# Turning z in the expert stage: two whole-array transposes in place of four half-array products

**Trace summary.** The page is one execution under the profiler, slowest core; times in us unless marked ns, Lnnn a source line. Parts: engine busy times, 40 slices in busy tenths (PEclk is TensorE's granted clock), DMA queues, the critical chain, the costliest instruction groups (busy, mean ns, idle before and its releaser), DMA issues. The chain is left out here.

```text
span 1361.6 us, 36390 instructions
## 1 busy us (share of the span) xinstructions
PE 1147.1 (84%) x11847; PEld 1085.4 (80%) x11847; DVE 790.5 (58%) x2533; ACT 681.3 (50%) x1524; POOL 388.8 (29%) x358
## 2 busy tenths in 40 slices
PE   1398994466489999999998499992999999999998
PEld 1398994244389899898997499992999999999998
DVE  3278977873833635436346367775556555655554
ACT  3265661255642233233233256652667777777775
POOL 6777200000100302103003025555123333333332
PEclk9698997675899999999999799995999999999999
DMA  8766512103511334234233789972111111111110
GB/s 198 180 97 141 120 37 60 34 1 113 228 28 35 74 90 101 62 97 103 68 93 85 221 258 293 301 233 84 35 42 43 44 45 42 45 43 44 46 44 21
DMA packets 166865, 133.72 MB, mean 98 GB/s; under 512 B 78101, under 2 KB 156044, under 8 KB 165488
## 3 DMA queue, kind: packets, MB, share of 16 engines
q1 hardware_dynamic: 152800, 112.22, 30.5%
q0 software_dynamic: 10384, 17.49, 4.2%
q10 hardware_dynamic: 3600, 3.01, 0.8%
HBM read 89.97 MB, written 43.53 MB: 98 GB/s over the span
## 5 line engine op out<-in xcount | busy, mean ns | idle before, releaser
L2127 POOL DMA_INDIRECT out_dram<-ob,oi x89 | 125.7, 1412 | 288.5 <-DVE ob L2181 283.0
L2237 PE MATMUL ph<-zt,wc 64*128 64x128 f32 x3204 | 198.0, 275 | 3.0 <-ACT zt L2139 1.4
L2237 PEld LDWEIGHTS ph<-zt,wc 64*128 64x128 f32 x3204 | 192.0, 189 | 6.9 <-issue 3.5
L2229 PE MATMUL py<-w2c,ht 64*128 64x192 f32 x2136 | 194.2, 327 | 2.1 <-DVE yb L2179 2.0
L1494 PE MATMUL pa<-wi,xn 96*85 96x96 f32 (+1 forms) x2048 | 185.5, 246 | 2.5 <-POOL mc L1346 2.5
L1494 PEld LDWEIGHTS pa<-wi,xn 96*85 96x85 f32 (+1 forms) x2048 | 180.4, 155 | 3.4 <-POOL mc L1346 2.8
L2152 ACT ACTIVATE ht<-ph,bc 128x128 f32<-128x128 f32 x534 | 156.5, 371 | 48.7 <-PE ph L2237 48.7
L2229 PEld LDWEIGHTS py<-w2c,ht 64*128 64x128 f32 x2136 | 172.6, 187 | 2.7 <-issue 1.3
L346 PE MATMUL ps_y<-wg,xt 128*112 128x192 f32 x672 | 125.8, 340 | 28.8 <-DVE yg L436 28.8
L1357 POOL TENSOR_TENSOR bd<-rr,mc 128x656 f32<-128x656 f32 x48 | 61.5, 1282 | 290.0 <-PE pb L1512 171.2
L1368 DVE COPY x<-pa 85x384 f32<-85x384 f32 x100 | 55.4, 554 | 145.6 <-PE pa L1494 144.1
(11 more groups left out here) (319 smaller groups left out, 1879.8 us busy)
## 6 DMA issues: line engine op xcount, KB each, us to landing
y<-yd SPq DMA_DIRECT2D x41, 384.0 KB, 5.1
gp<-kd SPq DMA_DIRECT2D x48, 246.0 KB, 2.8
xr<-xs SPq DMA_DIRECT2D x89, 98.0 KB, 1.9
yd<-yt SPq DMA_DIRECT2D x56, 144.0 KB, 1.9
hb<-h SPq DMA_DIRECT2D x41, 192.0 KB, 5.9
yd<-yt SPq DMA_DIRECT2D x40, 192.0 KB, 2.1
xg<-in_x SPq DMA_DIRECT2D x48, 112.0 KB
xg<-in_x SPq DMA_DIRECT2D x16, 294.0 KB
```

The source lines that it names most:

```text
L2127: pool.indirect_dma_start(out, bass.IndirectOffsetOnAxis(ap=oi[j][:, 0:1], axis=0), ob[j][:], None, bounds_check=bound, oob_is_err=False). ...
L2229: m = pe.matmul(py[h][:], ht[j][r, k, :], w2c[j % 2][r, k, :], start=(k == 0), stop=(k == FC - 1))
L2237: return pe.matmul(ph[c % 4][:, c // 4, :], wc[j][r, f:f + 128], zt[j][r, part, :], start=start, stop=stop, skip_group_check=True)
```

**Timings so far.**

| what | value |
|---|---|
| median of 3 runs | 1359.56 us (1353.19 to 1361.03) |
| profiled execution, span | 1361.6 us |
| expert stage on TensorE | from 951.4 us to the end |
| TensorE busy, 1200 to 1300 us | 100.00 us |
| ScalarE, VectorE busy, 1200 to 1300 us | 72.25, 59.81 us |
| mean step, turns at 1022.12 to 1342.69 us (72 tiles) | 4.45 us |
| ob to ob on VectorE where its loop jumps (1155.34 to 1159.97 us) | 4.63 us |
| ob to ob in VectorE's unrolled end (1338.18 to 1342.30 us) | 4.12 us |
| granted clock in the stage after 1000 us | 1.00 |

**Task.**

```python
def _L0_ffn_ref(x, Ws, bs, W1, b1, W2, b2):      # x is layernorm(h)
    B, S, D, F, E = (4, 512, 192, 768, 8)
    xt = x.reshape(-1, d)
    logits = xt @ Ws + bs
    probs = jax.nn.softmax(logits, axis=-1)
    routes = jnp.argmax(probs, axis=-1)
    prob_max = jnp.max(probs, axis=-1)
    h = jax.nn.gelu(jnp.einsum('td,edf->etf', xt, W1) + b1[:, None, :], approximate=False)
    y = jnp.einsum('etf,efd->etd', h, W2) + b2[:, None, :]
    out = jnp.take_along_axis(y, routes[None, :, None], axis=0)[0]
    return (out * prob_max[:, None]).reshape(b, s, d)

h = h + _L0_ffn_ref(_layernorm(h, axis=-1), ...)
```

**Modification.** The turn of `z` by four products with quarters of the identity (two halves of 64 rows, each for two column blocks, into two banks) becomes two transposes over all 128 rows into one bank; the copy to `zt` and the counts of the semaphore `turned` follow.

```diff
-        pz = ctx.enter_context(nc.psum_tensor("pz7", [128, 2, 512], F32))[:, :, 0:D - KR].rearrange(
-            "p h (k t) -> p h k t", k=2)
+        pz = bank(nc, ctx, "pz7", [128, 2, 128])
@@ scalar, take
-                act.wait_ge(turned, 2 * i + 6)
+                act.wait_ge(turned, i + 3)
                 act.wait_ge(hid, 10 * i + 10)
-                act.activation(zt[j][:, :, :].rearrange("p k (h t) -> p h k t", h=2), pz[:, :, :, :], ACT.Copy
+                act.activation(zt[j][:, :, :], pz[:], ACT.Copy
                                ).then_inc(zt_ok, 1)
@@ vector, normal
-                dve.wait_ge(turned, 2 * i + 2)
+                dve.wait_ge(turned, i + 1)
@@ tensor, turn
                 for k in range(2):
-                    for h in range(2):
-                        r = slice(h * KR, (h + 1) * KR)
-                        t = pe.matmul(pz[:, h, k, :], z[j][r, k * KT:(k + 1) * KT], ident[r, r],
-                                      start=True, stop=True, skip_group_check=True)
-                        if k == 1:
-                            t.then_inc(turned, 1)
+                    t = pe.transpose(pz[:, k, :], z[j][:, k * KT:(k + 1) * KT], ident[:])
+                t.then_inc(turned, 1)
@@ tensor, before the first turn
-            pe.sem_inc(turned, 4)
+            pe.sem_inc(turned, 2)
```

**After the run.** Change in run time: +0.46%.

| | before | after |
|---|---|---|
| median | 1360.51 us (12 runs) | 1368.40 us (12 runs, 1365.39 to 1370.41) |
| profiled execution, span | 1361.6 us | 1367.5 us |
| start of the first turn of the expert stage to start of the last | 951.4 to 1347.1, 395.7 us | 952.1 to 1353.0, 400.9 us |
| mean step in the middle of the stage, ob to ob | 4.45 us | 4.52 us |
| slowest and fastest such step | 4.65, 4.28 us | 4.65, 4.36 us |

The ratio of after to before is 1.0046, with a 95% interval of 1.0032 to 1.0061: the kernel is slower by about half a per cent. (The quotient of the two medians is 1.0058, also inside the interval; in the table of the experiments, too, the ratios are those on record with their intervals and not the quotients of medians.) The mean steps are those of VectorE's timeline between 1020 and 1300 us (1021.80 to 1297.83 before, 62 steps; 1022.09 to 1297.71 after, 61).

The account below looks back on a forecast made before the run. The prediction took VectorE's loop through xr, at nearly TensorE's pace, to bound the expert stage; slack of at most 0.05 us a tile plus 0.9 us on the last five gave 1 to 4 us saved, so 1357.5 us, within 1351 to 1363.

Parts of the forecast that it names:

- the price of the new turn: Expert stage, TensorE: two whole-array transposes take 0.22 us for the old turn's 0.39, saving 0.17 us a tile.
- The rival: Expert stage, TensorE: shape changes drain it twice a tile, 0.15 us each; turn 0.52, period 4.53, 1367 us; no own chance.
- The second loop: Expert stage, VectorE: ob frees xr, load, z, yb, next ob; about 4.40 us on average against the stage's 4.45.
- a slack of at most 0.05 us a tile: Expert stage: what is left to save between TensorE's and VectorE's loops, at most 0.05 us a tile.
- 0.9 us at the end: Last five tiles of the expert stage, VectorE's unrolled code with a period of 4.12 us: 0.17 times 5 is 0.9.

**Why the prediction was wrong.**

The prediction was 1357.5 us, within 1351 to 1363, and a change within 1% as by far the likeliest. The kernel took 1368.4 us, 0.5% slower: that it would stay within 1% was foreseen, the sign and the size were not.

**The step that failed: the price of the new turn.** The prediction had TensorE go from four half-array products at 0.39 us to two whole-array transposes at 0.22 us, and save 0.17 us a tile. The 0.22 is half of what four transposes take in the projection stage, among neighbours that are not half-array products; the change from one shape to the other was put at nothing. Here both neighbours are half-array products. The main cause of the slower time is that TensorE changes between half-array and whole-array work twice a tile, and this costs about 0.3 us: the step of 4.53 us is 4.01 for the two products, 0.22 for the transposes and 0.30 left over. The 0.22 in this sum is still the price from the projection stage, but three measurements agree on the rest. Moving one of the two transposes apart from the other, with no work added, lengthened the step by 0.34 us (1397.1 us). A whole-array product of 8 columns cost 0.29 us more than a pair of half-array products over the same rows and columns (steps of 4.92 and 4.63 us). And with VectorE's work shortened in both kernels, the turn as four half-array transposes, 0.12 us, gives a step of 4.13, and the turn as two whole-array transposes 4.53: of these 0.40 us, 0.10 are the difference of 0.22 and 0.12, and 0.30 remain. The new turn so cost 0.52 us in place of 0.22. Half of the 0.30 lies on the two neighbours and half in the turn itself, which takes 0.37 us and not 0.22.

The Trainium skill, on the page "TensorEngine Tiling (Array Packing)", section "Key Properties", says that changing the tiling mode, and not just the tile, drains TensorE. It gives no figure. The trace agrees: in the changed kernel the product ahead of the turn goes from 2.01 to 2.10 us and the one behind it from 2.01 to 2.06, with their instructions unchanged. That what TensorE does in this time is to empty is the page's word. What the traces show is that the weights are no longer loaded ahead: in the kernel before, the first weight load of the turn starts 0.11 us and that of the second product 0.06 us before the first product that uses it, and in the changed kernel both start together with it. How much of the 0.30 us this makes is not shown.

**The rival came true.** The prediction named this mechanism as the strongest way to a slower kernel, with 0.15 us each way, a turn of 0.52, a step of 4.53 and 1367 us. Measured were 0.30 for the pair, 4.53 us and 1368.4. The mechanism was seen; the 0.15 us had no row behind it, and that it came out to the hundredth is luck. It was given a small chance because no row of the kernel before puts whole-array work beside half-array work in this stage. That absence was a reason to leave the price open; it was taken as a price of zero.

**The transposes are not slow.** Four of them in halves take 0.12 us where four products took 0.39, and moving one whole-array transpose away from the other, with the same two still in the kernel, cost 0.34 us more. Two plain products over the whole array, in place of the two transposes, brought the step to 4.80 us and the time to 1390.8.

**The second loop was there.** The prediction held that VectorE's loop sets the pace beside TensorE, so that a saving on TensorE would not arrive. In that loop the finished tile `ob` frees an input buffer, the next rows are loaded into it, VectorE normalises them to `z`, adds up a tile in `yb` and finishes the next `ob`. That was right. With the turn left out of the kernel before, TensorE had 0.39 us less to do and the kernel took 1357.1 us, 0.3% less. The four half-array transposes alone, 0.27 us less, gave 1359.7 us, no difference. Only with a copy of 0.15 us and the read of the expert's number moved out of that loop, 0.29 us in all, did the saving arrive: 1336.1 us with the half-array transposes, 1354.3 with the old turn, 1323.7 with none.

**Why 0.13 us on TensorE became 0.07.** TensorE's step without waits grew from 4.40 to 4.53 us. But its mean step before was already 4.45, held there by VectorE's loop and its slow passage where the loop jumps. In the last 73 steps from turn to turn, from 1022 us on, the mean went from 4.45 to 4.53, 5.5 us in all; in the 15 steps ahead of them, where late loads hold TensorE up in both kernels, the changed one lost nothing (70.5 us against 70.8). From 1022 us on VectorE no longer holds TensorE up in the changed kernel: with the copy moved there, too, it took 1367.95 us. The same loop that would have hidden a gain also hid nearly half of the loss: with VectorE's loop shortened in both kernels, the change costs 13.7 us (1354.3 to 1367.95) and not 7.9.

**A slip in the sum.** The prediction added up a saving of 1 to 4 us, from a slack of at most 0.05 us a tile and 0.9 us at the end. Over the other 84 tiles the slack comes to 4.2 us, so the sum reaches 5. It changes nothing in the outcome.

**What to carry to other kernels.**

Count how often TensorE passes between parts of the array and the whole of it: here a passage there and back cost 0.3 us, more than the 0.17 us that the whole-array form was to save. Half of it showed on the neighbours, whose instructions had not changed. The sign of it in these traces is a weight load that starts together with its product and not ahead of it, though nothing was waited for (behind idle time a load can start so too). If work stands among half-array products, keep it in halves and look for the gain in the mode: half-array transposes took 0.12 us for 0.39. Before a faster engine is worth anything, look for a loop through the other engines with nearly the same period. A price read from rows with other neighbours can be too low: here 0.22 us stood for 0.52.

**What the runs showed of the hardware.**

- In the kernel before, and in the one with half-array transposes and VectorE's copy early, the first weight load of a group mostly ran 0.06 to 0.16 us ahead of its first product (all groups between 1100 and 1180 us), and in the projection stage the load for a whole-array transpose 0.16 us ahead (850.42 against 850.58). At each change between half-array and whole-array work, in the changed kernel and in the four others that have one, it started with the product, to within 0.01 us, in the same stretch.
- A pair of 8-column half-array products ahead of the turn cost 0.23 us a step (4.63 against 4.40), and a single one in the upper half 0.22 (4.62). That is nearly twice the 0.12 us of four half-array transposes of 64 columns in the same place. Why is open.
- The record of a transpose is longer than its price: the two of the changed kernel last 0.44 us together and the next product starts 0.37 after them, and the four of the half-array form last 0.29 to 0.30 and take 0.12.
- TensorE's busy share said 100.00 us of 100 (1200 to 1300 us) both at a step of 4.45 us and at 4.52, and 96.87 when a tenth of its work was left out and the pace stayed. The granted clock was 1.00 in all three. Busy time could not tell which loop set the pace; the starts and the releasers did.
